# Six shared units ahead of the experts, half of the final sum inside the expert stage, and the rope products at the end of the attention slot

### What does this kernel compute?

```python
x = x + 0.5 * _L0_ffn_ref(_layernorm(x), wg, shared_w1, shared_w2, expert_w1, expert_w2)
x = x + _L0_attn_ref(_layernorm(x), w_qkv, w_fproj, b_fproj, w_out, b_out)
x = x + 0.5 * _L0_ffn_ref(_layernorm(x), wg, shared_w1, shared_w2, expert_w1, expert_w2)

def _L0_ffn_ref(x, ...):            # 2048 tokens x 128, 64 experts, top 8, capacity 160, FFN 384
    shared_out = _swiglu(x, shared_w1, shared_w2)
    gates = softmax(x @ wg.T)
    w_topk, idx_topk = top_k(gates, 8)          # weights divided by their sum
    # order of the assignments by expert, rank within it, valid = rank < 160
    buf = zeros((64, 160, 128)).at[se, rank].set(x[st], mode='drop')
    h = einsum('ech,efh->ecf', buf, expert_w1)
    x1, x2 = split(h, 2)
    out = einsum('ecf,ehf->ech', x1 * silu(x2), expert_w2)
    y = where(valid, out[se, clip(rank, 0, 159)] * sw, 0)
    return shared_out + zeros((T, H)).at[st].add(y)

def _L0_attn_ref(x, ...):           # 8 sequences of 256, 16 heads of 64
    q, k, v = heads(x @ w_qkv.T)
    q = q * cos + rotate_half(q) * sin + fenc
    k = k * cos + rotate_half(k) * sin + fenc
    attn = softmax(q @ k.T * scale)
    return (attn @ v) @ w_out.T + b_out
```

### Which lines change?

Three parts. (1) In both expert stages the shared units of tiles 0 to 5 run ahead of the first group, straight from `xnT`; the groups of the first three steps have none, and group G from step 3 on still takes tile G. VectorE's side work on the weights moves to steps 1 and 2. (2) The block of the weighted sum is gone from the end: within the second expert stage, SyncE loads choices 4 to 7 of every token when all scatters but the last group's have landed, and choices 0 to 3 when that has landed too; VectorE, ScalarE and TensorE sum them in two halves. The split qkv weights no longer keep their memory through the second FFN. (3) In the attention VectorE makes the rope products of pair p+3 at the end of slot p, where it made those of p+2 after the maxima, and the weighted rows of a choice are added ahead of the second reciprocal; GpSimd's add goes along.

```diff
             SG = STEP_GROUPS
             GU = GE + 1
-            UNITS = SG * GU
+            LEAD = 6
+            LS = LEAD // SG
+            ALL_UNITS = EXPERTS + TILES
             HW = FC * CAPACITY
             SW = FC * P
...
+            def units(i):
+
+                return [(g, e) for g in range(SG) for e in ([None] if has_shared(i) else []) + list(range(GE))]
+
+            def unit(i, g, e):
+
+                if has_shared(i):
+                    return GU * (SG * i + g) + (0 if e is None else e + 1)
+                return LEAD + GE * (SG * i + g) + e
...
+                    def refill(i):
+                        for g, e in units(i):
                             if e is not None:
-                                sp.wait_ge(ob, UNITS * (i - 1) + u + 1)
-                                sp.dma_start(ring[:, e, :], wexp[bass.ds(STEP_EXPERTS * i + e, 1), :, :].rearrange(
-                                    "e p c -> (e p) c")).then_inc(w_landed[e], 16)
+                                r = GE * g + e
+                                sp.wait_ge(ob, two_back(i, g, e))
+                                sp.dma_start(ring[:, r, :], wexp[bass.ds(STEP_EXPERTS * i + r, 1), :, :].rearrange(
+                                    "e p c -> (e p) c")).then_inc(w_landed[r], 16)
+
+                    for i in range(1, LS + 1):
+                        refill(i)
...
+                    if out_dram is not None:
+                        def load(q, half):
+                            ts, c = slice(q * YB, (q + 1) * YB), slice(half * HALF * DIM, (half + 1) * HALF * DIM)
+                            sp.dma_start(yt[:, ts, c], ysrc[:, ts, c]).then_inc(y_in[q], 16)
+
+                        sp.wait_ge(sent[0], 16 * GT * STEPS)
+                        sp.wait_ge(sent[1], 16 * GT * (STEPS - 1))
+                        for q in range(QS):
+                            load(q, 1)
+                        sp.wait_ge(sent[1], 16 * GT * STEPS)
+                        for q in range(QS):
+                            sp.wait_ge(y_in[q], 16)
+                            load(q, 0)
+                        for q in range(QS):
+                            if q % 2 == 0:
+                                sp.wait_ge(summed, YB * HALF * (QS // 2 + q // 2 + 1))
+                            else:
+                                sp.wait_ge(joined, q // 2 + 1)
+                            sp.dma_start(dst[:, q * YB:(q + 1) * YB, :], x[:, q * YB:(q + 1) * YB, :]
+                                         ).then_inc(stored, 16)
+                        sp.wait_ge(stored, 16 * QS)
...
                         mm.then_inc(hb, 1)
 
-                    def down(i, u):
-                        U = UNITS * i + u
-                        e = expert(u)
+                    def up(i, u):
+                        g, e = units(i)[u]
+                        U = unit(i, g, e)
+                        if e is None:
+                            pe.wait_ge(xs_in, SG * i + g + 1 - LEAD)
+                            up_to(U, u % 2, shsb[:, :], xs[:, g, :], P)
+                        else:
+                            pe.wait_ge(w_landed[GE * g + e], 16 * i + 16)
+                            if e == 0:
+                                pe.wait_ge(xg_s, SG * i + g + 1)
+                            up_to(U, u % 2, ring[:, GE * g + e, :], xgT[:, g, e * CAPACITY:(e + 1) * CAPACITY], CAPACITY)
...
+                    def lead_up(t):
+                        up_to(t, t % 2, shsb[:, :], xnT[:, t * P:(t + 1) * P], P)
+
+                    def shared_down(U, h):
                         pe.wait_ge(ac, U + 1)
                         after(pe, os_, U)
...
                     def step(i, first, last):
-                        for u in range(UNITS):
-                            g, r = u // GU, u % GU
-                            if r == 2 and not (last and g == SG - 1):
-                                turn_in(*((i, g + 1) if g < SG - 1 else (i + 1, 0)))
-                            if u < UNITS - 1:
+                        todo = units(i)
+                        for u, (g, e) in enumerate(todo):
+                            r = u % (len(todo) // SG)
+                            if e == 1 and not (last and g == SG - 1):
+                                turn_in(*following(i, g))
+                            if u < len(todo) - 1:
                                 up(i, u + 1)
                             elif not last:
                                 up(i + 1, 0)
                             down(i, u)
                             if r in (0, 1) and not (first and g == 0):
-                                turn_out(*((i, g - 1) if g else (i - 1, SG - 1)), r)
-                            if last and u >= UNITS - 2:
-                                turn_out(i, g, u - UNITS + 2)
-
+                                turn_out(*preceding(i, g), r)
+                            if last and g == SG - 1 and e in (GE - 2, GE - 1):
+                                turn_out(i, g, e - GE + 2)
+
+                    pe.wait_ge(w_in, 16)
+                    lead_up(0)
+                    for t in range(LEAD - 1):
+                        lead_up(t + 1)
+                        if t == LEAD - 2:
+                            turn_in(0, 0)
+                        shared_down(t, t % 2)
                     up(0, 0)
-                    turn_in(0, 0)
+                    shared_down(LEAD - 1, 1)
                     step(0, True, False)
-                    step(1, False, False)
-                    with pe.Fori(2, STEPS - 1) as i:
+                    for i in range(1, LS + 1):
+                        step(i, False, False)
+                    with pe.Fori(LS + 1, STEPS - 1) as i:
                         step(i, False, False)
                     step(STEPS - 1, False, True)
+                    if out_dram is not None:
+                        for half in (1, 0):
+                            for m in range(QS // 2):
+                                n = (QS // 2 * (1 - half) + m) * HALF
+                                for j in range(HALF):
+                                    pe.wait_ge(scaled, n + j + 1)
+                                    mm = nc.tensor.matmul(ps[:, m, 0:YB * DIM], ident[:, :],
+                                                          z[:, m % 2, j, :, :].rearrange("p t d -> p (t d)"),
+                                                          start=(half == 1 and j == 0),
+                                                          stop=(half == 0 and j == HALF - 1), skip_group_check=True)
+                                mm.then_inc(psum, 1)
...
+                    for t in range(LEAD):
+                        silu_of(t, t % 2, SW)
+                    group_in(0, 0)
                     silu(0, 0)
-                    group_in(0, 0)
                     step(0, True, False)
-                    step(1, False, False)
-                    with act.Fori(2, STEPS - 1) as i:
+                    for i in range(1, LS + 1):
+                        step(i, False, False)
+                    with act.Fori(LS + 1, STEPS - 1) as i:
                         step(i, False, False)
                     step(STEPS - 1, False, True)
...
                     def aside(i, u):
-                        e = expert(u)
-                        if i == 0 and e is not None and split is not None:
-                            split_piece(e)
-                        elif i == 0 and u == 0:
-                            gate_sum()
-                            gate_share()
-                        elif i == 0 and u == GU:
-                            key_of()
-                        elif i == 1:
-                            (key_high, key_rest, key_low, lambda: keep(k0), lambda: keep(k1), lambda: order(0, 0),
-                             lambda: order(0, 1), lambda: order(1, 0), lambda: order(1, 1), weights)[u]()
-
-                    def product(i, u):
-                        U = UNITS * i + u
-                        w = SW if expert(u) is None else HW
+                        n = (i - 1) * STEP_EXPERTS + u
+                        if i == 0 and split is not None:
+                            split_piece(u)
+                        elif 0 <= n < len(weighing):
+                            weighing[n]()
+
+                    def gate_key():
+                        gate_sum()
+                        gate_share()
+
+                    weighing = (gate_key, key_of, key_high, key_rest, key_low, lambda: keep(k0), lambda: keep(k1),
+                                lambda: order(0, 0), lambda: order(0, 1), lambda: order(1, 0), lambda: order(1, 1),
+                                weights)
...
-                    product(0, 0)
+                    product_of(0, 0, SW)
+                    for t in range(LEAD):
+                        if t < LEAD - 1:
+                            product_of(t + 1, (t + 1) % 2, SW)
+                        else:
+                            product(0, 0)
```

(143 more changed lines are left out.)

131 lines of the change are left out of this document (27 added, 104 removed).

### What does the profiler show before the change?

The page is one execution under the profiler, slowest core; times in us unless marked ns, Lnnn a source line. Parts: engine busy times, 40 slices in busy tenths (PEclk is TensorE's granted clock), DMA queues, the critical chain, the costliest instruction groups (busy, mean ns, idle before and its releaser), DMA issues. The chain is left out here.

```text
span 1004.2 us, 20241 instructions
## 1 busy us (share of the span) xinstructions
PE 880.5 (88%) x6488; PEld 775.5 (77%) x6488; DVE 630.3 (63%) x1638; ACT 518.7 (52%) x1388; POOL 434.2 (43%) x436
## 2 busy tenths in 40 slices
PE   4749999999905999999999999997659999999927
PEld 3749999999904777777777777775649999999914
DVE  8928733333317989898989988785944643333317
ACT  3413333333302888888888888885333333333307
POOL 4057777777412222222222222222037777777420
PEclk9999999999965999999999999997559999999978
DMA  9726777777246100000000000004205777777327
GB/s 335 297 95 217 230 231 233 229 237 233 85 136 222 43 2 2 0 0 0 0 0 0 0 0 0 1 1 175 82 18 179 229 238 237 237 229 228 123 103 295
DMA packets 45478, 130.61 MB, mean 130 GB/s; under 512 B 8498, under 2 KB 17012, under 8 KB 45300
## 3 DMA queue, kind: packets, MB, share of 16 engines
q1 hardware_dynamic: 34320, 107.69, 32.6%
q0 software_dynamic: 10240, 20.99, 6.6%
q10 hardware_dynamic: 868, 1.31, 0.4%
HBM read 107.94 MB, written 22.02 MB: 129 GB/s over the span
## 5 line engine op out<-in xcount | busy, mean ns | idle before, releaser
L742 DVE TENSOR_TENSOR f_ehid<-f_esil,ps 128x480 f32<-128x480 f32 (+1 forms) x160 | 101.5, 635 | 259.9 <-ACT f_esil L627 247.0
L554 PE MATMUL ps<-f_xgT,f_ring 128*128 128x160 f32 x1536 | 233.0, 302 | 1.7 <-ACT f_xgT L614 1.7
L503 POOL DMA_INDIRECT f_xg<-xn_rows,f_take x160 | 164.2, 1026 | 136.3 <-issue 136.3
L554 PEld LDWEIGHTS ps<-f_xgT,f_ring 128*128 128x128 f32 x1536 | 217.0, 193 | 2.5 <-issue 2.5
L627 ACT ACTIVATE f_esil<-ps 128x480 f32<-128x480 f32 (+1 forms) x160 | 88.7, 554 | 243.3 <-PE ps L554 243.3
L969 POOL TENSOR_TENSOR at_m<-at_m 128x512 f32<-128x512 f32 x64 | 82.2, 1284 | 262.4 <-DVE at_m L1132 262.4
L514 POOL DMA_INDIRECT y_rows<-f_og,f_put x160 | 161.1, 1007 | 74.4 <-issue 45.7
L1322 ACT ACTIVATE at_prob<-ps,at_nmax 128x256 f32<-128x256 f32 x256 | 117.7, 472 | 49.5 <-DVE at_nmax L1139 49.5
L571 PE MATMUL ps<-f_ehid,f_ring 128*128 128x160 f32 x768 | 125.3, 300 | 0.0
L571 PEld LDWEIGHTS ps<-f_ehid,f_ring 128*128 128x128 f32 x768 | 110.6, 191 | 0.0
L1151 DVE TENSOR_SCALAR at_prob<-at_prob,at_rinv 128x256 f32<-128x256 f32 x128 | 107.3, 877 | 2.3
(11 more groups left out here) (156 smaller groups left out, 1475.9 us busy)
## 6 DMA issues: line engine op xcount, KB each, us to landing
f_ring<-in_wexp SPq DMA_DIRECT2D x128, 576.0 KB, 5.0
y_rows<-zeros SPq DMA_DIRECT2D x16, 512.0 KB, 6.1
at_yt<-y_rows SPq DMA_DIRECT2D x8, 1024.0 KB, 4.8
ws_yt<-y_rows SPq DMA_DIRECT2D x8, 1024.0 KB, 12.0
f_xg<-xn_rows,f_take POOLq DMA_INDIRECT x160
y_rows<-f_og,f_put POOLq DMA_INDIRECT x160
xn_rows<-f_xn SPq DMA_DIRECT2D x8, 256.0 KB, 11.1
f_later<-in_wqkv SPq DMA_DIRECT2D x1, 1536.0 KB, 6.9
```

The source lines that it names most:

```text
L503: nc.gpsimd.indirect_dma_start(xg[:, G % SG, c, :], None, xn_dram, bass.IndirectOffsetOnAxis(take[:, n:n + 1], 0), bounds_check=last_token ...
L554: mm = nc.tensor.matmul(ps[:, HB + 2 * (u % 2) + half, f * w:(f + 1) * w], weights[:, half * FFN + f * P:half * FFN + (f + 1) * P], moving ...
L742: nc.vector.tensor_tensor(hid[:, u % 2, 0:w], sil[:, u % 2, 0:w], ps[:, HB + 2 * (u % 2), 0:w], ALU.mult).then_inc(ac, 1)
```

### How long did it take before?

| | |
|---|---|
| median of 3 runs | 1005.84 us (1005.66 to 1007.4) |
| the profiled execution | 1005.95 us, span 1004.2 us |
| PE busy | 880.5 us (88%) |
| DVE busy | 630.3 us (63%) |
| ACT busy | 518.7 us (52%) |
| POOL busy | 434.2 us (43%) |
| mean granted clock of TensorE | 0.937 |

### What happened to the run time?

The kernel now needs 2.5% less time.

The kernel after takes 980.73 us (median of 8 runs, 978.56 to 983.37), the one before 1006.14 us (median of 8). The ratio is 0.9751, with a 95% interval from 0.9738 to 0.9764: faster by 25.4 us. The forecast was 978 us, between 960 and 990. The execution of the kernel after that the profile shows took 982.92 us, 2.2 us above the median, so its rows account for 23.3 us of the gain.

What follows compares the result with a forecast made beforehand. Limits taken: loading in the tail, GpSimd's transfers in the expert stages, a loop through ScalarE as long as the attention slot. Gains of 15 + 11 + 2 = 28 us gave 978 us, between 960 and 990.

Steps and rivals of the forecast that it cites:

- The tail, forecast 15 us: End of the kernel: half the bytes load under the last group, no drain, four choices summed after the last load; about 15 us gained.
- The expert stages, forecast 11 us: Both expert stages: shared units fill TensorE's 5.61 us wait for first gathered rows; 5 to 6 us from each, 11 in both.
- a start of the first group about 4 us later: Expert stages: six shared units, partly at the low clock, outlast the wait, delaying first group and first scatter about 4 us.
- GpSimd's rate of transfers: Expert stages: 10 transfers a group at 1.3 us each, as long as TensorE's group with shared unit; last gather not earlier.
- The attention, forecast 2 us: Attention slots: earlier rope products mostly turn one TensorE wait into another; shorter VectorE scalings, layer norm slots may gain; 2 us counted.
- one reading behind it: Attention: TensorE waits 0.39 us a slot for the rope products; if that fell out in full, 25 us more gained.
- What sets the attention slot: Attention: the loop of scores, maximum, exponentials, copy, v product and projection is already as long as the slot.
- its rival, TensorE's own work: Attention, posed with the follow-up runs: TensorE's work sets the slot; 0.23 us less in 64 slots gives about 15 us; no chance given.
- The stated way to a slower result: Attention: VectorE at the slot's end delays the next maximum about 0.6 us in 64 slots, 38 us, for 1016 us; slower 0.04.

### Why was the prediction right in the sum, and which of its terms were not?

**The main cause.** The change is worth 25.4 us. The largest part of it is the tail: half of the rows are now loaded while the last group is computed and scattered, and no block boundary stands ahead of the loads. From the first transfer of the last scatter to the end are 32.2 us where they were 44.6 us, 12.4 us less. With the loads of choices 4 to 7 held back until the last scatter had landed, the kernel took 988.4 us, 7.7 us more; by the spans of the tail the early loads are 6.7 us, and 5.7 us were gained without them. The shared units ahead of the first group come second: with them back in their groups the kernel took 991.0 us, 10.2 us more, of which 9.5 us lie in the two expert stages. With the attention's order of before it took 983.8 us, 3.1 us more.

**The tail, forecast 15 us, measured 12.4 us.** The step was that half of the bytes move early, so that some 12 us of the 23.6 us of loading stay behind the last scatter, and a little more. The mechanism held, and what spills over was put too small. The loads took 15.7 us behind the last scatter's landing (959.25 to 974.97 us), because the last of the early ones landed only at 962.6 us. Against the run with the loads held back the first load is issued 8.9 us earlier (1.5 us ahead of the last group's scatter instead of 7.5 us behind its start), but from the first issue to the last landing the 16 loads take 27.7 us instead of 25.5, so 6.7 us are left. The last scatter transfer landed 5.3 us after its issue beside the early loads and 2.2 us after it without them. That is no loss that is shown: the mean busy share of the DMA engines was 1.05 from 955 to 960 us and 1.00 from 960 to 965 us, so the engines had loads to move meanwhile. The 5.7 us without early loads are three differences: the first load is issued 7.5 us after the start of the last group's scatter instead of 12.8 us (5.4 us), the work behind the last landing takes 5.9 us instead of 8.2 us (2.3 us), and 16 loads of 512 KB take 25.5 us where 8 of 1,024 KB took 23.6 us (1.9 us lost). Whether the row length or the number of loads makes these 1.9 us was not tried.

**The expert stages, forecast 11 us, measured 8.1 us between the two traces and 9.5 us by undoing the part.** The five shared units taken out of the later groups of a stage are an estimated 11 us of TensorE's time. The prediction put the loss on two things: a start of the first group about 4 us later, and with it of the first scatter; and GpSimd's rate of transfers, 10 a group at 1.3 us each. The first group did start later, its transposes coming 11.5 us after the first gather in the second stage where it was 8.0 us (12.0 us against 9.6 us in the first stage). The first scatter did not follow by as much: it came 1.6 us later in the second stage and 0.7 us in the first. What the prediction left out is the state in which TensorE reaches the first group. It now comes from the shared units at the high clock, and the first expert's up product took 1.87 us where it had taken 3.54 us in the second stage (granted clock 0.50, the level of 1.2 GHz, before, and 1.00, 2.4 GHz, after) and 3.28 us in the first. The second thing is real. The last gather, counted from the first, did not move earlier, as the prediction said; it came 1.3 and 2.3 us later. Ten transfers are 13 us a group, a group of TensorE without its shared unit is 10.9 us, so TensorE caught up with the gathers and waited 4.7 us for gathered rows in the first expert stage and 4.2 us in the second. With one scatter transfer less in each group, which leaves out a fifth of the rows, these waits vanished, the last gather came 14.6 us earlier, and the two stages shortened by another 5.1 and 3.5 us; the kernel took 969.1 us. So work moved into the wait at the start gave back time only until the next limit, the transfers.

**The attention, forecast 2 us, measured 2.6 to 3.1 us.** The size was right, and one reading behind it was wrong. The prediction said that TensorE waited 0.39 us a slot for the rope products. It did not. That idle time is of the weight loads alone, while the matmuls of the step before were still running. Before the change the matmuls of the values began at 505.42 us and lasted 1.08 us, and the product of q and k started at 506.43 us, 1.01 us behind their start. In the kernel after, where the rope products are ready a pair earlier, it started 1.02 us behind their start, with the same 0.39 us shown. The period of a sequence stayed at 45.7 us. The 3 us lie in the last sequence, which from GpSimd's last copy of x to the last maxima takes 48.0 us where it took 51.1 us; what shortens it there was not tried. The Trainium skill, Perfetto Trace Analysis, section Tensor Engine Instruction, says that the end of a matmul in a profile is an estimate from its size; it is one more reason to read a short gap of TensorE from the starts on both of its rows.

**What sets the attention slot was named rightly**, and two runs tell it apart from its rival, TensorE's own work. The loop is: scores, maximum, exponentials, ScalarE's copy of q and k, its copy of the output, the v product, projection, scores. With the third partial product of q and k taken out, two matmuls a slot (an estimated 15 us of TensorE's time over 64 slots) the kernel took 979.2 us, 1.6 us less and hardly clear of the spread, and the v product's weight load stood 0.31 us waiting for the copy of the output. With only that copy moved ahead of the one of q and k, all the arithmetic kept, it took 970.6 us, 10.1 us less, and the sequence period fell from 45.65 to 44.11 us. A time that ignores TensorE's work and follows one copy on ScalarE is set by the loop. What limits the slot once the copy is moved was not tried.

**What the shorter scalings bought.** VectorE's two scalings fell from 1.66 to 0.62 us once GpSimd's add of 1.3 us no longer ran beside them. The Trainium skill, SBUF — State Buffer, section Who interferes with whom, says that `tensor_scalar` in a 2-port mode and a GpSimd instruction block each other whole, and that `tensor_reduce` never contends. This case's traces agree with both: the add now runs beside the maxima, which take 686 ns on average in both kernels. But the scalings are not in the loop, though VectorE's maxima are, so 57.5 us less of VectorE's busy time moved the end by some 3 us. With the attention's order of before, VectorE was busy for 628.3 us again.

**The stated way to a slower result**, VectorE at the slot's end delaying the next maximum, did not come about: ahead of the maxima VectorE still stood idle for TensorE's scores, 0.71 us in the slot at 492.82 us, so the rope products had room.

### What carries over to other kernels?

Look for an idle stretch whose end is fixed by something else (first gathers, a last scatter) and put independent work there, but price the gain by the next limit: here GpSimd's 13 us of transfers a group left 4 to 5 of the 11 us in each stage, and loads issued 8.9 us earlier gained 6.7 us on DMA engines that were full. Before a short wait on the weight loads' row is counted, compare the starts on the matmul row with a slot in which nothing has to be waited for: here both were 1.0 us apart. Where one loop through several engines sets the period, shortening work off the loop gives nothing, and the order of two small copies on an engine of the loop can be worth 1% of the kernel: here 10 us for an exchange of two calls.

### What did the runs show of the hardware that was not expected?

A scatter transfer of 128 rows of 512 bytes lands 2.2 us after its issue when the DMA queues are otherwise quiet, and 5.3 us after it when eight loads of 512 KB were queued from 6.7 us earlier on. The weight-load row shows 0.38 to 0.39 us of idle ahead of the product of q and k in the slots read, before and after: before it is put down to VectorE's rope products, after to "issue". And TensorE can be slow where the profile's clock does not show it: in the first expert stage of the kernel before the granted clock stands at 1.00 from 55 to 75 us, yet the 12 matmuls of the first shared unit's up product took 2.93 us, as long as in the second stage at a granted clock of 0.50, against 1.50 us for a later unit.
